# Full-height bias and selector matmuls, two pairs of score banks, separate row buffers, and no unread matmuls in a graph-attention kernel

## The edit

Four things are done together. The bias and selector operands, which held 2 or 16 partitions, get all 128, the added ones zero, so those matmuls use the full height of TensorE. In the second stage the six matmuls a step into a bank that nothing reads are gone; the score banks become two pairs, used in turn; and the linked row has one bank where it had two. In the first stage projected rows and state rows, which shared columns of one buffer, get a buffer each, and GpSimd copies the shared columns from one to the other.

```diff
-        pick = sb("pick", [A2, H, P], F32R)
+        pick = sb("pick", [P, H, P], F32R)
-        b1_rows = sb("b1_rows", [2, D], F32R)
-        bias_rows = sb("bias_rows", [2, D], F32R)
-        ones_rows = sb("ones_rows", [2, CH], F32R)
+        b1_rows = sb("b1_rows", [P, D], F32R)
+        bias_rows = sb("bias_rows", [P, D], F32R)
+        ones_rows = sb("ones_rows", [P, CH], F32R)
...
-            ev = sb("ev", [P, 4, Q, RW], F32, st)
+            ev = sb("ev", [P, 4, Q, DX], F32, st)
+            es = sb("es", [P, 4, Q, DS], F32, st)
...
-                        sp.dma_start(rows(xp_rows, o, 0, DX), ev[:, k, :, 0:DX]).then_inc(rows_out[k], 16)
-                        sp.dma_start(rows(state_rows, o, 0, DS), ev[:, k, :, A2:RW]).then_inc(rows_out[k], 16)
+                        sp.dma_start(rows(xp_rows, o, 0, DX), ev[:, k]).then_inc(rows_out[k], 16)
+                        sp.dma_start(rows(state_rows, o, 0, DS), es[:, k]).then_inc(rows_out[k], 16)
...
+                    if e.live:
+                        k = e.slot(4)
+                        pool.wait_ge(evicted, Q * (e.n + 1))
+                        own_wait(pool)
+                        pool.tensor_copy(es[:, k, :, 0:D], ev[:, k, :, A2:DX]).then_inc(copied, 1)
...
-            sT = sb("sT", [A2, 2, 512], F32R, st)
+            sT = sb("sT", [P, 2, 512], F32R, st)
...
-            pG = ps("pG", [P, 2, 4, P], st)
+            pG = [ps(f"pG{k}", [P, 2, 4, P], st) for k in range(2)]
-            pK = ps("pK", [P, 512], st)
-            pF = [ps(f"pF{k}", [P, 512], st) for k in range(2)]
+            pF = ps("pF", [P, 512], st)
...
-                        for _ in range(6):
-                            nc.tensor.matmul(pK[:].rearrange("p (t n) -> p t n", t=4), identb[:], identb[:].rearrange("p (t n) -> p t n", t=1).broadcast_to([P, 4, P]), start=True, stop=True)
-                        if c.after(2):
-                            pe.wait_ge(kept_made, c.n - 1)
+                        if c.after(1):
+                            pe.wait_ge(kept_made, c.n)
...
-                            if q.after(4) or i > 0:
-                                pe.wait_ge(largest, q.n + i)
+                            if q.after(4) or i > 1:
+                                pe.wait_ge(largest, q.n + i - 1)
                             for h in range(2):
-                                whole_bank = pG[:, h].rearrange("p t n -> p (t n)")
+                                whole_bank = pG[i % 2][:, h].rearrange("p t n -> p (t n)")
```

More of the change, by code:

```diff
@@ L144, in gat_kernel @@
             lbcol = sb("lbcol", [P, KC], F32, st)
[L145 to L149, removed]
+            row_f = sb("row_f", [P, 2, D], F32, st)
+            row_high = sb("row_high", [P, 2, D], F32R, st)
+            row_low = sb("row_low", [P, 2, D], F32, st)
+            row_part = sb("row_part", [P, 2, D], F32, st)
+            ones_f = sb("ones_f", [P, CH], F32, st)
             zero = sb("zero", [P, 2, DS], F32, st)
-            pickf = sb("pickf", [A2, H, P], F32, st)
+            pickf = sb("pickf", [P, H, P], F32, st)
             poweri = sb("poweri", [P, 2], I32, st)
@@ L170, in _ @@
                 for k, v in enumerate((bias, b1)):
-                    sp.dma_start(row_f[:, k], v.rearrange("(a n) -> a n", a=1).broadcast_to([2, D])).then_inc(loaded, 16)
+                    sp.dma_start(row_f[:, k], v.rearrange("(a n) -> a n", a=1).broadcast_to([P, D])).then_inc(loaded, 16)
                 sp.dma_start(wf[:], w.rearrange(by_row, p=P)).then_inc(loaded, 16)
@@ L244, in _ @@
                 dve.wait_ge(turned0, 1)
-                nc.vector.tensor_tensor(row_f[:, 1], pb[0:2, 0, 0:D], row_f[:, 1], ALU.add).then_inc(folded, 1)
+                nc.vector.tensor_tensor(row_f[:, 1], pb[:, 0, 0:D], row_f[:, 1], ALU.add).then_inc(folded, 1)
                 dve.wait_ge(folded, 6)
@@ L249, in _ @@
                 nc.vector.tensor_tensor(row_low[:], row_f[:], row_high[:].bitcast(F32), ALU.subtract)
-                nc.vector.tensor_scalar(row_part[:], row_high[:].bitcast(F32), ident[0:2, 0:1], None, ALU.mult).then_inc(folded, 1)
+                nc.vector.tensor_scalar(row_part[:], row_high[:].bitcast(F32), ident[:, 0:1], None, ALU.mult).then_inc(folded, 1)
                 dve.wait_ge(folded, 8)
                 for k, rows_of in enumerate((bias_rows, b1_rows)):
-                    nc.vector.scalar_tensor_tensor(rows_of[:], row_low[:, k], ident[0:2, 1:2], row_part[:, k], ALU.mult, ALU.add)
+                    nc.vector.scalar_tensor_tensor(rows_of[:], row_low[:, k], ident[:, 1:2], row_part[:, k], ALU.mult, ALU.add)
             @block.scalar
@@ L264, in _ @@
                 for c in range(KC):
-                    ins = nc.tensor.matmul(pb[0:2, 0, 0:D], lbcol[:, c:c + 1].broadcast_to([P, 2]), w1f[:, c],
+                    ins = nc.tensor.matmul(pb[:, 0, 0:D], lbcol[:, c:c + 1].broadcast_to([P, P]), w1f[:, c],
                                            start=(c == 0), stop=(c == KC - 1))
@@ L307, in gat_kernel @@
             evicted = sem("evicted", st)
+            copied = sem("copied", st)
             self_scored = sem("self_scored", st)
@@ L338, in step @@
                         sp.wait_ge(self_scored, 2 * (o.n + 1))
+                        sp.wait_ge(copied, o.n + 1)
                         if not o.looped and o.n == NC - 1:
                             sp.wait_ge(rows_out[(k - 1) % 4], 32 * ((o.n - 1) // 4 + 1))
-                        sp.dma_start(rows(xp_rows, o, 0, DX), ev[:, k, :, 0:DX]).then_inc(rows_out[k], 16)
-                        sp.dma_start(rows(state_rows, o, 0, DS), ev[:, k, :, A2:RW]).then_inc(rows_out[k], 16)
+                        sp.dma_start(rows(xp_rows, o, 0, DX), ev[:, k]).then_inc(rows_out[k], 16)
+                        sp.dma_start(rows(state_rows, o, 0, DS), es[:, k]).then_inc(rows_out[k], 16)
                 pipeline(sp, step, NC, DEPTH, 8)
@@ L351, in _ @@
             def _(dve):
-                nc.vector.memset(ev[:, :, :, DX:DX + H], 1.0).then_inc(one_set, 1)
+                nc.vector.memset(es[:, :, :, D:D + H], 1.0).then_inc(one_set, 1)
                 def step(at):
@@ L390, in step @@
                         dve.wait_ge(self_scored, 2 * s.n + 1)
-                        nc.vector.scalar_tensor_tensor(ev[:, k, :, DX + H:RW], self_raw[:, j], SLOPE, self_raw[:, j], ALU.mult, ALU.max).then_inc(self_scored, 1)
+                        nc.vector.scalar_tensor_tensor(es[:, k, :, D + H:DS], self_raw[:, j], SLOPE, self_raw[:, j], ALU.mult, ALU.max).then_inc(self_scored, 1)
                     for l in range(3):
@@ L442, in step @@
                 def step(at):
-                    f, c = at(2), at(3)
+                    f, c, e = at(2), at(3), at(7)
                     if f.live:
@@ L474, in step @@
                             act.wait_ge(times_w, Q * e.n + q + 1)
-                            ins = nc.scalar.activation(ev[:, k, q, 0:DX], p1[:, q, 0:DX], ACT.Copy)
+                            ins = nc.scalar.activation(ev[:, k, q], p1[:, q, 0:DX], ACT.Copy)
                             ins.then_inc(evicted, 1)
@@ L579, in gat_kernel @@
             sT_ready = sem("sT_ready", st)
+            sT_cleared = sem("sT_cleared", st)
             apart_ready = sem("apart_ready", st)
@@ L684, in _ @@
             def _(act):
+                act.wait_ge(sT_cleared, 1)
                 def step(at):
@@ L716, in step @@
                             act.wait_ge(spread_out, u.n - 4)
-                        nc.scalar.activation(sT[:, k % 2], pE[0:A2], ACT.Copy).then_inc(sT_ready, 4)
+                        nc.scalar.activation(sT[0:A2, k % 2], pE[0:A2], ACT.Copy).then_inc(sT_ready, 4)
                         act.wait_ge(mask_in[k], (u.n - 4 * k) + 16)
@@ L740, in step @@
                             nc.tensor.matmul(pS[:, 0:A2], m32[:, k, 1], new[:, k1, D:DS], start=not c.after(2), stop=True).then_inc(state_linked, 1)
-                        for _ in range(6):
-                            nc.tensor.matmul(pK[:].rearrange("p (t n) -> p t n", t=4), identb[:], identb[:].rearrange("p (t n) -> p t n", t=1).broadcast_to([P, 4, P]), start=True, stop=True)
+                        if c.after(1):
+                            pe.wait_ge(kept_made, c.n)
+                        pe.wait_ge(old_landed[k], 4 * (c.n - k) + 16)
+                        ins = nc.tensor.matmul(pF[:, 0:D], ident[:], old[:, k, 0:D], start=True, stop=not c.after(1))
                         if c.after(2):
-                            pe.wait_ge(kept_made, c.n - 1)
-                        pe.wait_ge(old_landed[k], 4 * (c.n - k) + 16)
-                        ins = nc.tensor.matmul(pF[j][:, 0:D], ident[:], old[:, k, 0:D], start=True, stop=not c.after(1))
-                        if c.after(2):
-                            nc.tensor.matmul(pF[j][:, 0:D], m32[:, k, 2], new[:, k2, 0:D], start=False, stop=False)
+                            nc.tensor.matmul(pF[:, 0:D], m32[:, k, 2], new[:, k2, 0:D], start=False, stop=False)
```

(7 more changed lines are left out.)

## What the kernel has to compute

```python
h = relu(layernorm(x))
xp = (h @ W).reshape(n, 8, 32)                 # projected rows
a_src = einsum('nhd,hd->nh', xp, att_src)
a_dst = einsum('nhd,hd->nh', xp, att_dst)
e = leaky_relu(a_src[src] + a_dst[dst], 0.2)   # edges, and each node to itself
m = segment_max(e, dst)
ex = exp(e - m[dst])
alpha = ex / (segment_sum(ex, dst)[dst] + 1e-16)
out = segment_sum(alpha[:, :, None] * xp[src], dst)
r = out + bias + h
hn = layernorm(r) * ln_g + ln_b
return x + relu(hn @ W1 + b1) @ W2 + b2
```

## Baseline

| What | Value |
| --- | --- |
| Time, median of 3 | 4542.84 us (4500.58 to 4560.39) |
| Profiled execution | 4542.05 us, its span 4540.2 us |
| TensorE (PE) busy | 4063.1 us, 89% of the span |
| VectorE (DVE) busy | 2651.5 us, 58% |
| ScalarE (ACT) busy | 2375.8 us, 52% |
| GpSimd (POOL) busy | 2259.1 us, 50% |
| DMA | 753.80 MB, mean 166 GB/s |

### One profiled run, no edit

One profiled execution on the slowest core, in us unless ns is written; L12 is line 12 of the kernel. 1 busy time (PEld: TensorE's weight loads), 2 busy tenths in 40 slices (PEclk: granted clock), 3 DMA queues, 4 the chain that ended last, 5 costly groups with the idle time before them and its releaser, 6 DMA issues. The chain is left out here.

```text
span 4540.2 us, 84519 instructions
## 1 busy us (share of the span) xinstructions
PE 4063.1 (89%) x21652; PEld 2990.2 (66%) x21748; DVE 2651.5 (58%) x8372; ACT 2375.8 (52%) x5441; POOL 2259.1 (50%) x2471
## 2 busy tenths in 40 slices
PE   7999999999777777777777777759999999999999
PEld 5888888888644444444444444437777777777777
DVE  6666666666434444444444444447777777777776
ACT  5777777777511111111111111148888888888885
POOL 2222222222244444444444444367778777787774
PEclk9999999999967788877778788879999999999999
DMA  6888888888712222221222222145555555565553
GB/s 204 288 289 285 287 287 286 287 288 286 248 50 58 62 59 63 63 58 54 58 59 59 63 63 59 47 155 203 205 205 208 206 205 203 204 208 206 203 205 117
DMA packets 446113, 753.80 MB, mean 166 GB/s; under 512 B 36762, under 2 KB 339228, under 8 KB 445980
## 3 DMA queue, kind: packets, MB, share of 16 engines
q1 hardware_dynamic: 411484, 669.69, 43.7%
q0 software_dynamic: 34496, 82.74, 6.5%
HBM read 384.33 MB, written 367.97 MB: 166 GB/s over the span
## 5 line engine op out<-in xcount | busy, mean ns | idle before, releaser
L517 PE MATMUL p<-wx,hT 128*128 128x272 f32 x4704 | 798.4, 306 | 0.0
L517 PEld LDWEIGHTS p<-wx,hT 128*128 128x128 f32 x4704 | 629.9, 189 | 75.6 <-issue 0.2
L1087 PE MATMUL p<-nT,w1p 128*128 128x512 f32 x2352 | 637.4, 407 | 3.1 <-DVE uT L951 3.1
L1075 PE MATMUL p<-w2p,uT 128*128 128x256 f32 x4704 | 599.4, 284 | 0.9 <-DVE y L981 0.9
L638 POOL DMA_INDIRECT state_rows<-new,taken_r x196 | 197.8, 1009 | 772.6 <-DVE weight L833 453.1
L691 ACT ACTIVATE stt<-pS 128x8 f32<-128x8 f32 x196 | 34.7, 177 | 1044.5 <-DVE stt L794 1036.5
L1075 PEld LDWEIGHTS p<-w2p,uT 128*128 128x128 f32 x4704 | 564.7, 189 | 1.5 <-issue 1.5
L456 POOL TENSOR_TENSOR norm<-ven,half 128x4 f32<-128x4 f32 x196 | 202.5, 1033 | 718.8 <-issue 712.1
L1004 POOL TENSOR_TENSOR r<-hs_,msg 128x1024 f32<-128x1024 f32 x196 | 468.7, 2391 | 118.6 <-issue 75.5
L1087 PEld LDWEIGHTS p<-nT,w1p 128*128 128x128 f32 x2352 | 415.2, 189 | 123.4 <-issue 51.9
L951 DVE SCALAR_TENSOR_TENSOR uT<-p,uT 128x512 fp32r<-128x512 f32 x392 | 270.8, 691 | 355.6 <-ACT uT L1034 355.6
(11 more groups left out here) (147 smaller groups left out, 7541.9 us busy)
## 6 DMA issues: line engine op xcount, KB each, us to landing
xp_rows<-ev SPq DMA_DIRECT2D x196, 544.0 KB, 3.4
state_rows<-ev SPq DMA_DIRECT2D x196, 544.0 KB, 4.8
xs<-in_x SPq DMA_DIRECT2D x196, 512.0 KB, 5.3
xs_<-in_x SPq DMA_DIRECT2D x196, 512.0 KB, 3.4
msg<-state_rows SPq DMA_DIRECT2D x196, 512.0 KB, 5.1
out<-y SPq DMA_DIRECT2D x196, 512.0 KB, 3.2
mask_rows<-mk SPq DMA_DIRECT2D x49, 384.0 KB, 2.4
mks<-mask_rows SPq DMA_DIRECT2D x49, 384.0 KB, 3.4
```

Source lines behind the costliest of these rows:

```text
L517: nc.tensor.matmul(p1[:, q, 0:DX], hT[d][:, j, c, q * P:(q + 1) * P], wx[e][:, c], start=(n == 0 and c == 0), stop=False)
L1075: ins = nc.tensor.matmul(p3[:, q // 2, (q % 2) * D:(q % 2 + 1) * D], uT[d][:, j, c, q * P:(q + 1) * P], w2p[e][:, c], start=(n == 0 and c ...
L1087: nc.tensor.matmul(p2[:, o_], w1p[e][:, c, o_ * P:(o_ + 1) * P], nT[d][:, j, c], start=(n == 0 and c == 0), stop=False)
```

## A guess before measuring

TensorE was taken to limit the first and third stages, a loop through engines the middle one. 4,543 less 470 (middle), 90 (first) and 60 (third) gives 3,920 us, range 3,690 to 4,150.

## Timing with the edit

The edit saved 18.4% of the run time.

The changed kernel takes 3698.6 us (median of 4, 3697.41 to 3703.59) against 4533.83 us (4500.58 to 4560.39): a ratio of 0.8163, 95% interval 0.8106 to 0.822, or 835 us less. The profiled span goes from 4540.2 to 3696.8 us. The stages split those 843 us by the first and last starts of TensorE's groups: the first stage's products ran from 39.1 to 1225.1 us and now from 39.8 to 935.7 (290 us less); the third stage's transposes ran from 3013.2 to 4515.7 us and now from 2319.3 to 3673.5 (148 us less); about 405 us are the middle stage's. Its step is read from the start of each step's first matmul, 195 steps apart: 8.70 us before, 6.67 us after. First the group before, then after: durations, then the first and the last start.

The account below looks back on a forecast made before the run.

Parts of the forecast that it names:

- the price of a short bias matmul: First stage: a two-row bias matmul delays the next by 0.31 us against about 0.17; 0.14 times 784 is 110 us.
- 0.15 us: Third stage: gain taken for each of 392 bias matmuls, 60 us in all, bounded by 497 against 271 ns.
- The limit that was feared for the first stage: First stage: it may meet another limit after the change, so 90 us are counted there, not 110.
- 6.3 us a step and 470 us: Middle stage: expected step after both cuts in its loop, from 8.7 us, and the gain of about 470 us.
- the six unread matmuls go and bring 2.1 us a step: Middle stage: the unread matmuls stand ahead of the row linking VectorE waits for; removing them saves 421 us, 2.1 a step.
- the second pair brings 1.9 us: Middle stage: a second pair of score banks takes TensorE's wait for the maximum away, 253 and 113 us idle, 1.9 a step.
- 3.7 busy us a step: Middle stage: GpSimd's busy time a step, with four transfers to issue, coming close behind the loop and giving some gain back.
- The way to a slower end: Clock falls to 1.2 GHz, step stays 8.7 us, GpSimd's copy paces the first stage: about 4,680 us; slower had chance 0.03.

## Looking back

### Why the prediction was right, and where its steps were off

The forecast was 3,920 us, in a range from 3,690 to 4,150; the kernel takes 3698.6 us, 9 us above the lower end. The direction was right. The gain was 835 us and not the 620 forecast, because one term, the price of a short bias matmul, was sized at about a third. That the total still lies in the range is in part luck.

**The main cause is matmul height.** Putting the bias matmuls alone back at two rows takes the changed kernel from 3698.6 to 4141.93 us: 443 of the 835 us. Their columns are the same either way. TensorE loads the weights of the next matmul while one runs (in the changed kernel's third stage the bias load starts 0.24 us ahead of its matmul, under those before it), but at a passage between a matmul of 128 rows and one of two, neither load ran ahead, and in the third stage the loads idled 0.37 and 0.25 us around each bias matmul. A group of seven matmuls there took 2.02 us and now takes 1.62. With 64 rows instead of two the first stage's products ended at 1221.8 us against 1225.1 before the change, so 64 rows cost nearly as much. With the two short matmuls of a third-stage step side by side ahead of the others, one stretch in place of two, they cost 80 us, where apart they cost 148. So the cost goes with the passages. The Trainium skill, TensorEngine Tiling (Array Packing), section Key Properties, says that changing the tiling mode, not just the tile, drains TensorE. If matmuls of 64 rows or fewer run in another tiling mode, which the traces do not name, that rule makes one among full ones pay on both sides, and the trace agrees, with 0.39 us a passage there and back.

**The mis-sized term: 0.14 us a bias matmul.** For the first stage the forecast took only the delay behind the bias matmul, 0.31 us, and set it against 0.17, the mean spacing of the matmuls around it. That spacing held the other half of the cost: from the first of the six matmuls before a bias matmul to its start it was 0.95 us, and now it is 0.75. The delay behind the bias matmul is now 0.12. So each was worth 0.39 us, not 0.14. For the third stage the forecast took 0.15 us, under a bound of 0.23 from two mean durations (497 and 271 ns); measured are 148 us over 392 matmuls, or 0.38. That is above the bound, for these durations do not show what the neighbours lose. The first stage gained 290 us (90 forecast) and the third 148 (60 forecast).

**The limit that was feared for the first stage was moved by the change itself.** The forecast cut the first stage's gain from 110 to 90 us for another limit. The stage moved 287 GB/s at a DMA share of 0.86 and now moves 380 at a share of 1.00, with TensorE busy all 800 us of the window read; which of the two would bind next is not shown. With the shared buffer put back and GpSimd's copy left out, so that stores go in pieces of 1,088 bytes, the kernel took 3759.92 us: 352 GB/s at a share of 1.04, TensorE busy 769 of 800 us, and ScalarE waited for stores. So 61 of the 835 us need the unbroken rows. GpSimd's copies cost nothing that shows: with them in place and the bias matmuls back at two rows, the first stage's products ended at 1226.5 us, against 1225.1 before the change.

**The middle stage: nearly the right sum, by partly wrong reasons and so partly by luck.** Forecast were 6.3 us a step and 470 us, measured 6.67 us and 405. The step "the six unread matmuls go and bring 2.1 us a step" failed: they brought nothing that can be told from the spread of the runs. With one pair of banks and 16-row selectors a step took 8.70 us with them (the kernel before, which also had a second bank for the linked row) and 8.73 without. There the clock took back what their time gave: with them 69 of 194 steps ran wholly at the full granted clock, in 7.1 us; without them none did, and 113 ran wholly at half of it, in 9.3 us. In the changed kernel a step is 6.67 us with and without them, and they fill a wait: TensorE's idle time for the gather is 252 us without them and 103 with. The step "the second pair brings 1.9 us" came out in size: 8.73 us against 6.86 with 16-row selectors, though the clock went from 0.58 to 0.72 with it. But the forecast missed that full-height selectors do the same without a second pair: 8.73 against 6.95 us. So either of them is nearly enough, and undoing both brings back 412 us, while one at a time costs 54 or 41. The loop was the cause: row linking, gain, maximum, score matmuls, next link. VectorE's state sum, which adds a chunk's gathered and linked states, waited last for TensorE's link in 187 of 195 steps before the change and in 190 with one pair and 16 rows. A second pair takes the wait for the maximum off it; full height shortens the score matmuls on it, from 2.50 to 1.71 us at the lower clock, where a whole step fell from 9.30 to 8.26 us. The rest of the 1.8 us goes with the granted clock, 0.90 instead of 0.58. That the height itself moved the clock, and not the shorter loop, is not shown. One reading was low: GpSimd's "3.7 busy us a step" divides 722 us by 196 steps, but the window of 1,600 us holds 184, which gives 3.9.

**The way to a slower end did not come.** It was that without the unread matmuls the clock falls and a step stays at 8.7 us, while GpSimd's copy paces the first stage. The clock did not fall: 0.79 in the middle stage before, 0.80 after. But the danger was real: with one pair of banks and 16-row selectors it fell to 0.58, and a step took 8.73 us. The first stage was not paced by GpSimd, which was busy 414 of 800 us there.

**What holds the middle stage now.** In most steps it is a loop through GpSimd's gather of old states. VectorE's state sum waited last for that gather in 140 of 195 steps, where it had been 8; those steps took 6.4 us in the mean. In the other 55 it waited for TensorE's link, and those took 7.5 us. First before the change, then after: busy us, mean ns, idle before and the releaser that ended most of it.

```profile
L794 DVE TENSOR_TENSOR stt<-old,pS 128x16 f32<-128x16 f32 x195 | 33.4, 171 | 675.0 <-PE pS L740 650.6
```

```profile
L804 DVE TENSOR_TENSOR stt<-old,pS 128x16 f32<-128x16 f32 x195 | 33.4, 171 | 444.5 <-DMA old<-state_rows,taken_r 310.7
```

The same 6.67 us in the kernel with one pair, full-height selectors and unread matmuls is another balance: there TensorE's link came last in 137 of 195 steps. The timeline of the changed kernel shows the loop: a chunk's state sum; behind it in VectorE's order the new row of the chunk before; 1.0 us later that row's scatter, which in the kernel waits for it (the profile names a later instruction of VectorE); then the gather for the next chunk, which GpSimd issues behind that scatter and which lands 2.8 us after its issue (median); then the next chunk's state sum, 6.26 us after the first.

```profile
1613.48 0.17 DVE L804 TENSOR_TENSOR stt<-old,pS 128x16 f32<-128x16 f32 x1 [2.28 <-DMA old<-state_rows,taken_r]
...
1614.14 0.41 DVE L821 TENSOR_TENSOR new<-kept,pV 128x256 f32<-128x256 f32 x1
...
1615.59 1.00 POOL L646 DMA_INDIRECT state_rows<-new,taken_r  x1 [1.29 <-DVE weight L843]
...
1616.89 0.97 POOL L658 DMA_INDIRECT old<-state_rows,taken_r  x1 [0.31 <-issue]
...
1619.74 0.17 DVE L804 TENSOR_TENSOR stt<-old,pS 128x16 f32<-128x16 f32 x1 [2.23 <-DMA old<-state_rows,taken_r]
```

This is read from the waits; issuing the gather ahead of the scatter was not tried. What the single bank for the linked row costs or brings was not tried alone either.

### What to carry to other kernels

In this kernel a short matmul among full-height ones cost the passage there and back (0.39 us), not its own columns: pad it to full height with zeros, or put short ones side by side; read the gaps of the weight loads on both sides, and do not take the spacing of its neighbours as the undisturbed one. When several parts of a change act on one loop, undoing them one at a time can show almost nothing (54, 9 and 41 us here) though together they hold all of it (412 us for two of them), so undo them in pairs. Filler work for the clock should be judged by time a step, not by its busy time.

### What was not expected of the hardware

- A two-row load is as short as a full one (median 182 against 188 ns in the third stage before); only its start differs. With 64 rows the cost is nearly the same as with two.
- Sixteen-row selectors went with a lower granted clock than full-height ones in three of four comparisons (0.58 and 0.90, 0.80 and 0.98, 0.72 and 0.80), though TensorE was busy for a larger share of the stage; the fourth, 0.90 and 0.91, is too close to tell. In the second, the kernel before, the linked row's banks differed too.
- Unread matmuls in the kernel with one pair and full height made a step shorter, 6.95 to 6.67 us, and this goes with the clock: steps wholly at full clock took 6.6 us in both, and with them 182 of 194 steps were such, without them 131.
- With stores in pieces of 1,088 bytes the first stage moved 352 GB/s at a full DMA share, with unbroken rows of 4,352 bytes 380 GB/s.
